# Two-layer graph kernel: packing of the last units on VectorE, another order of the head, and two streams three ticks apart

### What is the reference?

```python
support = x @ weight
mask = (adj != 0)
rank = jnp.cumsum(mask, axis=1)
deg = rank[:, -1:]
k = jnp.minimum(deg, 100.0)
pos = rank - (deg - k)
w = mask * jnp.where(pos > 0, 0.5 ** (k - pos), 0.0)
x = layernorm(x + w @ support + bias)
deg = jnp.clip(jnp.sum(adj, axis=1, keepdims=True) + 1.0, 1.0, None)
h = (adj @ x + x) / deg
z = relu(jnp.concatenate([x, h], axis=1) @ W + b)
out = layernorm(x + z / jnp.maximum(jnp.linalg.norm(z, axis=1, keepdims=True), 1e-12))
```

### What was edited?

GpSimd no longer casts the last four units: VectorE packs each in four copies of 512 elements (`pack`, after the copies of ticks 20, 22, 24 and 25), and `nat` keeps the order of `stage`. The first unit is loaded ahead of x, in four row pieces, and is turned piece by piece; the upper half of `sup` is made in two halves, with the steps that ScalarE had at the head moved to VectorE except the middle part. The streams stand three ticks apart, not five; `RING` is 8; the parameters are loaded earlier. The first three parts of `finish_layer0` come in one tick. `adjT` and the PSUM bank of a turned group are laid out in another order; the aggregations of 193 columns have 194. `xb`, `xT` and `t3` have no tiles of their own. In TensorE's program the first five ticks are written out, and the early aggregations of quarters 0 and 1 change places.

```diff
-RING = 7
+RING = 8
 TURNED = 4
+PARAMS_AT = 5
+PACKS = (20, 22, 24, 25)
+WHEN = {0: (0, 1, 2), 1: (3,), 2: (4,), 6: (6,), 7: (7,)}
 WRING = 4
 LAG = 3
-BEHIND = 5
+BEHIND = 3
 LEAD = 2
 STEPS = 2 * NB
 TICKS = STEPS + BEHIND
-ENDS = (NB - 1 + LAG + LEAD, NB - 1 + LAG + LEAD + BEHIND + 1)
+ORDER = (0, 1, 2, 3, 5, 4) + tuple(range(6, TICKS))
+ENDS = (NB - 1 + LAG + LEAD, NB - 1 + LAG + LEAD + BEHIND)
 PT = NB // 2
-XT0 = 6
+XT0 = 7
...
-        adjT = sb("adjT", [P, Q, NB, CH], BF16)
-        nat = sb("nat", [P, TURNED, QB, RT, P], BF16)
+        adjT = sb("adjT", [P, Q, QB, RT, QB, P], BF16)
+        nat = sb("nat", [P, TURNED, RT, QB * P], BF16)
         wts = sb("wts", [P, 2, WRING, CH], BF16)
         xs = sb("xs", [P, NB, D], F32)
-        xb = sb("xb", [P, NB, D], F32)
-        xT = sb("xT", [P, NB // 2, P], F32)
...
-        x1T = sb("x1T", [P, Q, 2, P], F32)
+        x1T = sb("x1T", [P, 2, 2, P], F32)
...
+        xT = t1[:, :, :].rearrange("p (k t) d -> p k (t d)", t=2)
         t2 = sb("t2", [P, NB, D], F32)
-        t3 = sb("t3", [P, RT, D], F32)
+        t3 = x1T[:, 0, :, :].rearrange("p k (t d) -> p (k t) d", t=2)
...
-        for m in range(TICKS):
+        for m in ORDER:
...
-            def load_part(h, landed):
-                n = slice(h * 2 * P, (h + 1) * 2 * P)
-                for r in range(2):
-                    sp.dma_start(stage[:, 0, 2 * r:2 * r + 2, n],
-                                 adj_v[0, QB - 1][:, 2 * r:2 * r + 2, n]).then_inc(landed, 16)
-
+            for r in range(RT):
+                sp.dma_start(stage[:, 0, r, :], adj_v[0, QB - 1][:, r, :]).then_inc(adj_first[r], 16)
             load_x(1)
-            load_part(1, adj_first)
-            load_part(0, adj_loaded[0])
             for u in range(1, len(units)):
                 q, k = units[u]
-                if u == 2:
+                if u == 3:
                     load_x(0)
-                if u == RING:
+                if u == PARAMS_AT:
...
-                sp.wait_ge(nat_ready, i + 1)
-                sp.dma_start_transpose(
-                    out=adjT[:, q, QB * k:QB * (k + 1), :].rearrange("p b (r n) -> p (b r) n", n=P),
-                    in_=nat[:, i, :, :, :].rearrange("p b r n -> p (b r n)")).then_inc(turned[i], 16)
+                sp.wait_ge(nat_ready, RT * (i + 1))
+                sp.dma_start_transpose(out=adjT[:, q, k, :, :, :].rearrange("p r b n -> p (r b) n"),
+                                       in_=nat[:, i, :, :].rearrange("p r n -> p (r n)")).then_inc(turned[i], 16)
...
-            def pack(i):
-                u = len(units) - TURNED + i
-                pool.wait_ge(adj_loaded[u % RING], 16 * (u // RING + 1) + (16 if u % RING == 0 else 0))
-                nc.gpsimd.tensor_copy(nat[:, i, :, :, :],
-                                      stage[:, u % RING, :, :].rearrange("p r (b n) -> p b r n", n=P)).then_inc(nat_ready, 1)
-
...
-            act.wait_ge(xT_done, 1)
-            nc.scalar.copy(xT[:, 4:8, :], acc[:, 2:4, :].rearrange("p a (b n) -> p (a b) n", n=P)).then_inc(xT_ready, 1)
-            act.wait_ge(sup_done, 1)
-            nc.scalar.activation(sup[:, PT:NB, 0:D], acc[:, 6:8, :].rearrange("p a (b d) -> p (a b) d", d=D),
-                                 ACT.Copy, scale=SUP_SCALE).then_inc(sup_hi, 1)
-            act.wait_ge(sup_left, 1)
-            nc.scalar.copy(sup[:, PT:NB, D:2 * D], left32[:, PT:NB, :]).then_inc(sup_mid, 1)
+            def sup_middle(h):
+                act.wait_ge(sup_left, h + 1)
+                nc.scalar.copy(sup[:, upper(h), D:2 * D], left32[:, upper(h), :]).then_inc(sup_mid, 1)
...
+                if tick == BEHIND + 1:
+                    weights(1, tick - BEHIND)
+                if tick == BEHIND:
+                    weights(1, 0)
                 if tick < STEPS:
                     weights(0, tick)
+                if tick == BEHIND - 1:
+                    sup_middle(0)
+                if tick == BEHIND:
+                    sup_middle(1)
...
-                    if tick == ENDS[q] + 2:
+                    if tick == ENDS[q]:
...
-                if tick >= BEHIND:
+                if tick > BEHIND + 1:
...
+            def pack(i):
+                u = len(units) - TURNED + i
+                wait_adj(dve, u)
+                for r in range(RT):
+                    nc.vector.tensor_copy(nat[:, i, r, :], stage[:, u % RING, r, :]).then_inc(nat_ready, 1)
...
-            for m in range(TICKS):
-                if m == 2:
-                    dve.wait_ge(sup_hi, 1)
-                    nc.vector.scalar_tensor_tensor(out=left32[:, PT:NB, :],
-                                                   in0=acc[:, 6:8, :].rearrange("p a (b d) -> p (a b) d", d=D),
-                                                   scalar=SUP_SCALE, in1=sup[:, PT:NB, 0:D],
-                                                   op0=ALU.mult, op1=ALU.subtract).then_inc(sup_left, 1)
-                if m == 3:
-                    dve.wait_ge(sup_mid, 1)
-                    nc.vector.tensor_tensor(sup[:, PT:NB, 2 * D:3 * D], left32[:, PT:NB, :], sup[:, PT:NB, D:2 * D],
-                                            ALU.subtract).then_inc(sup_ready, 1)
+            def sup_high(h):
+                bank = acc[:, 6 - 2 * h, :].rearrange("p (b d) -> p b d", d=D)
+                dve.wait_ge(sup_done, h + 1)
+                link(nc.vector.tensor_scalar(sup[:, upper(h), 0:D], bank, SUP_SCALE, None, ALU.mult))
+                nc.vector.scalar_tensor_tensor(out=left32[:, upper(h), :], in0=bank, scalar=SUP_SCALE,
+                                               in1=sup[:, upper(h), 0:D], op0=ALU.mult,
+                                               op1=ALU.subtract).then_inc(sup_left, 1)
+
+            def sup_low(h):
+                dve.wait_ge(sup_mid, h + 1)
+                nc.vector.tensor_tensor(sup[:, upper(h), 2 * D:3 * D], left32[:, upper(h), :], sup[:, upper(h), D:2 * D],
+                                        ALU.subtract).then_inc(sup_ready, 1)
+
+            for m in ORDER:
+                if m == BEHIND:
+                    dve.wait_ge(xT_done, 1)
+                    nc.vector.tensor_copy(xT[:, 4:8, :], acc[:, 2:4, :].rearrange("p a (b n) -> p (a b) n", n=P)).then_inc(
+                        xT_ready, 1)
+                    sup_high(0)
+                if m == BEHIND + 2:
+                    sup_high(1)
+                    sup_low(0)
+                if m == BEHIND + 1:
+                    sup_low(1)
...
-                for q in (1, 0):
-                    if ENDS[q] <= m < ENDS[q] + 8:
-                        finish_layer0(q, m - ENDS[q])
+                for q in (0, 1):
+                    for part in WHEN.get(m - ENDS[q], ()):
+                        finish_layer0(q, part)
                 if group_at(m) and not turned_by_dma(m):
                     q, bp = group_at(m)
                     bank = tmp_bank(("adj", q, bp))
-                    nc.vector.tensor_copy(adjT[:, q, 2 * bp:2 * bp + 2, :],
-                                          bank.bitcast(BF16).rearrange("p (k n) -> p k n", k=2)).then_inc(
+                    nc.vector.tensor_copy(adjT[:, q, bp // 2, :, bp % 2 * 2:bp % 2 * 2 + 2, :],
+                                          bank.bitcast(BF16).rearrange("p (r k n) -> p r k n", r=RT, k=2)).then_inc(
                         tmp_read[number[("adj", q, bp)] % 2], 1)
+                for i in range(TURNED):
+                    if m == PACKS[i]:
+                        pack(i)
...
+            def transpose_first():
+                banks = [tmp_bank(("adj", 0, NB // 2 - 1 - i)).bitcast(BF16) for i in range(2)]
+                halves = stage[:, 0, :, :].bitcast(BF16)
+                for r in range(RT):
+                    pe.wait_ge(adj_first[r], 16)
+                    for i in range(2):
+                        for k in range(2):
+                            j0 = (2 * (1 - i) + k) * P
+                            last = nc.tensor.transpose(banks[i][:, (2 * r + k) * P:(2 * r + k + 1) * P],
+                                                       halves[:, r, 2 * j0 + 1:2 * (j0 + P):2], ident16[:, :])
+                        if r == RT - 1:
+                            last.then_inc(tmp_full, 1)
...
-                        last = nc.tensor.matmul(agg[g][:, r, 0:PD + 1], adjT[:, g, b, r * P:(r + 1) * P],
-                                                ysp[:, b, 0:PD + 1], start=first, stop=(b == NB - 1),
+                        last = nc.tensor.matmul(agg[g][:, r, 0:PD + 2], adjT[:, g, b // QB, r, b % QB, :],
+                                                ysp[:, b, 0:PD + 2], start=first, stop=(b == NB - 1),
...
-            pe.wait_ge(ident32_ready, 1)
-            transpose_x(1, acc_bank(2)).then_inc(xT_done, 1)
             pe.wait_ge(consts, 1)
-            transpose_adj(0)
-            pe.wait_ge(w0_loaded, 32)
-            pe.wait_ge(xT_ready, 1)
-            support(1, acc_bank(6)).then_inc(sup_done, 1)
```

(98 more changed lines are left out.)

6 lines of the change are left out of this document (3 added, 3 removed).

### What does the profiler show before the change?

One profiled execution on the slowest core, in us unless ns is written; L12 is line 12 of the kernel. 1 busy time (PEld: TensorE's weight loads), 2 busy tenths in 40 slices (PEclk: granted clock), 3 DMA queues, 4 the chain that ended last, 5 costly groups with the idle time before them and its releaser, 6 DMA issues.

```text
span 110.2 us, 2369 instructions
## 1 busy us (share of the span) xinstructions
PE 92.9 (84%) x876; PEld 74.2 (67%) x876; DVE 58.5 (53%) x170; ACT 58.2 (53%) x126; POOL 25.8 (23%) x48
## 2 busy tenths in 40 slices
PE   0385699999999999999999979999999999996000
PEld 0283278877777877778677657678989899995000
DVE  1025127564534256995658031317368339999981
ACT  0605344397656656567758866634214208479640
POOL 6200000000000133677665100000000000367870
PEclk9999769999999999999999999999999999999955
DMA  2999999997999999999899600000000000000224
GB/s 60 297 309 334 381 387 386 388 358 267 387 386 388 386 388 387 387 379 150 192 211 179 144 3 0 6 0 0 0 6 0 0 0 0 6 0 1 47 52 94
DMA packets 22314, 20.23 MB, mean 184 GB/s; under 512 B 13600, under 2 KB 14624, under 8 KB 22304
## 3 DMA queue, kind: packets, MB, share of 16 engines
q1 hardware_dynamic: 22144, 20.06, 61.1%
q10 hardware_dynamic: 160, 0.03, 0.1%
HBM read 17.47 MB, written 0.52 MB: 163 GB/s over the span
## 4 chain that ended last, share of the span: by engine, by line
PE 72%; DVE 14%; DMA 4%; issue 4%; ACT 3%; SPq 1%; DVEq 0%
PE acc L862 18%; PE cnt L849 12%; PE cnt L851 12%; PE tmp L833 10%; PE acc L893 7%; PE cnt L893 5%; DMA stage<-in_adj_dram 4%; PE tmp L881 3%; DVE stats L443 3%; DVE t L567 2%; PE acc L907 2%; ACT wts L329 2%; PE tmp L872 1%; DVE t L578 1%; PE tmp L907 1%
## 5 line engine op out<-in xcount | busy, mean ns | idle before, releaser
L329 ACT ACTIVATE wts<-cnt 128x512 int16<-128x512 f32 x64 | 37.8, 597 | 23.9 <-PE cnt L851 23.4
L862 PEld LDWEIGHTS acc<-sup,wts 128*128 128x128 bf16 x256 | 23.2, 99 | 13.8 <-issue 0.5
L862 PE MATMUL acc<-sup,wts 128*128 128x192 bf16 x256 | 31.6, 248 | 0.0
L532 DVE COPY adjT<-tmp 128x1024 bf16<-128x1024 bf16 x24 | 16.5, 688 | 21.3 <-PE tmp L833 21.3
L849 PE MATMUL cnt<-adjT,rest 128*128 128x512 bf16 x60 | 23.2, 387 | 2.5 <-ACT wts L329 2.4
L851 PE MATMUL cnt<-adjT,suffix 128*128 128x512 bf16 x64 | 25.0, 391 | 0.0
L833 PE MATMUL tmp<-ident,stage 128*128 128x128 bf16 x192 | 15.5, 227 | 0.9 <-DMA stage<-in_adj_dram 0.9
L280 POOL TENSOR_TENSOR adjT<-adjT,ident 128x128 bf16<-128x128 bf16 x16 | 6.7, 449 | 39.7 <-PE cnt L851 39.7
L833 PEld LDWEIGHTS tmp<-ident,stage 128*128 128x128 bf16 x192 | 13.3, 103 | 2.4 <-issue 2.1
L284 POOL TENSOR_TENSOR small<-square,power 128x4 f32<-128x4 f32 (+1 forms) x4 | 4.2, 1056 | 35.3 <-DVE square L599 35.3
L893 PE MATMUL acc<-ysp,adjT 128*128 128x193 bf16 x128 | 12.4, 247 | 0.0
(11 more groups left out here) (98 smaller groups left out, 82.6 us busy)
## 6 DMA issues: line engine op xcount, KB each, us to landing
stage<-in_adj_dram SPq DMA_DIRECT2D x15, 1024.0 KB, 12.1
stage<-in_adj_dram SPq DMA_DIRECT2D x4, 256.0 KB, 4.1
xs<-in_x_dram SPq DMA_DIRECT2D x2, 256.0 KB, 5.6
out_dram<-xs SPq DMA_DIRECT2D x3, 128.0 KB, 2.0
out_dram<-xs SPq DMA_DIRECT2D x2, 64.0 KB, 1.7
wd<-in_L_gnn_W_dram SPq DMA_DIRECT2D x4, 16.0 KB, 8.8
adjT<-nat SPq DMA_TRANSPOSE x4, 6.2
wd<-in_L_gnn_weight_dram ACTq DMA_DIRECT2D x2, 16.0 KB, 3.6
```

Source lines behind the costliest of these rows:

```text
L329: nc.scalar.activation(wts[:, c, n % WRING, :].bitcast(I16), cnt[:, c, :], ACT.Relu).then_inc(w_ready[c], 1)
L532: nc.vector.tensor_copy(adjT[:, q, 2 * bp:2 * bp + 2, :], bank.bitcast(BF16).rearrange("p (k n) -> p k n", k=2)).then_inc(tmp_read[number[ ...
L862: last = nc.tensor.matmul(acc[:, c * RT + r, 0:PD], wts[:, c, n % WRING, r * P:(r + 1) * P], sup[:, b, :], start=(b == NB - 1 and r % 2 == ...
```

### How fast was the old version?

| | before |
|---|---|
| time, median of 2 runs | 112.64 us (111.64 to 113.64) |
| the profiled execution: time | 111.95 us |
| the profiled execution: span | 110.2 us |
| TensorE matmul (PE) busy | 92.9 us (84%) |
| VectorE (DVE) busy | 58.5 us (53%) |
| ScalarE (ACT) busy | 58.2 us (53%) |
| GpSimd (POOL) busy | 25.8 us (23%) |
| chain that ended last | PE 72%, DVE 14%, DMA 4%, issue 4%, ACT 3% |

### Faster or slower?

The edit cost 1.8% of the run time.

The changed kernel is slower: 114.68 us (median of 11 runs, 113.29 to 115.73) against 113.94 us (median of 10 runs, 111.64 to 115.6), and the ratio of the times is 1.0183 with a 95% interval of 1.0123 to 1.0243. The ratio, and every median from here on unless all runs are named, leaves out the runs that lie over 1.5% above the fastest of the same kernel in the same set of runs, six of the ten of the kernel before among them. So counted the kernel before took 112.3 us and the changed one 114.3 us, 2.0 us more, which agrees with the traced spans (110.2 and 112.0 us).

What follows compares the result with a forecast made beforehand. TensorE was taken to set the end from about 14 us, behind a chain of waits. 3.5 less 1.5, plus 0.5, less 0.3 gave 2.2 us off, with the clock 2.8: 109.8 us, range 106.3 to 113.5.

Steps and rivals of the forecast that it cites:

- I put the head at 3.5 us less: Kernel start: sup steps off ScalarE, second count near 9.3 us not 11.38, first weighing near 13 us; 3.5 us less.
- The 0.6 us that I added for the clock: Head: a little more gain if the granted clock, 0.62 before, holds there, bringing 2.2 us off to 2.8.
- The copies on VectorE: Last units' packing: 16 copies at 0.35 us, some 16 us of work in 12 us; TensorE waits about 1.5 us.
- the slow VectorE instruction beside GpSimd's cast: Last units' casts: the 2.12 us VectorE instruction for 256 elements goes along with GpSimd's 1.89 us casts.
- Closer streams: Near 65 us: streams closer together save a wait of about half a microsecond.
- The first final sums later by 0.3 us: End of kernel: first finished sums come about 0.3 us later against TensorE's end, a loss of 0.3 us.
- The way to the other side that I named: Last units' packing: copies cost 0.6 us, VectorE has 20 us, TensorE waits 5 us or more; about 115 us; slower 0.16.

### Why was the prediction wrong?

I predicted 109.8 us, 2.8 us less than before; the changed kernel took 2.0 us more (ratio 1.0183), and its traced span was 1.8 us longer. The largest error by far is one term: I put the head at 3.5 us less, and it was nothing.

Two marks divide the span in what follows: the first finish, where VectorE starts on the first quarter that is through layer 0 (44.06 us before, 46.12 us after), and the first final sum (90.86 and 92.94 us).

**The main cause of the measured outcome.** The kernel loses its time between these marks: it takes 46.8 us as before, though closer streams left it 1.97 us less work there. TensorE's waits between 50 and 70 us rose from 0.71 to 2.01 us, and they come with the new schedule of VectorE's finish of the first two quarters, three steps in one tick and the second quarter a tick sooner. With the old schedule and all else of the change kept, including VectorE's 16 copies, the kernel took 113.00 us against 114.16 on the same chip, and the waits fell from 2.01 to 0.61 us. A further 0.6 us of the span is the new order of the last aggregations, shown by the traces alone. The second large part is the first unit's loading in row pieces: with column halves in its place the changed kernel took 112.99 us and not 114.2 to 114.3, with a span 0.9 us shorter, and in a kernel that otherwise has only the closer streams, row pieces took the time from 112.48 to 113.56 us and the span from 110.7 to 111.7. This loss does not show at the first finish of the changed kernel, for it ate up what the rest of the new head had gained. The parts were put back one at a time; all together they were not tried.

**"I put the head at 3.5 us less": this step failed, it was nothing.** I had reasoned that the second count waits for ScalarE, so that taking sup off ScalarE moves it from 11.38 to 9.3 us and the first weighing from 15.23 to 13 us. They came at 10.43 and 16.03 us. I looked only at the engine named in that wait, and not at what the new first step needs. Before, the first group could be turned at 5.99 us, when half of the unit was there. A row piece holds a quarter of every block, so nothing can be counted before the fourth, and TensorE turned that one only at 7.89 us, after a wait of 1.76 us for the DMA; the first count started at 9.16 us. TensorE then waited 0.92 us more before 17.45 us, for a copy that stood on VectorE behind a step of sup; with that step moved behind the copy it was 0.55 us. At the first finish the head was 0.09 us later than before, once the 1.97 us of work that the closer stream does earlier are set against it. With column halves the first finish came 0.89 us earlier than with row pieces; so the rest of the rewritten head is worth about 0.8 us, not 3.5, and the row pieces spent it. Nor did column halves bring the forecast: the second count then came at 9.00 us, as I had said, but the first weighing still only at 15.17 us. TensorE now has two counts and two turned groups more to do ahead of that weighing, some 1.8 us of work by the starts in the trace (2 x 0.43 + 2 x 0.45); I had named the two counts and set the weighing at 13 us all the same. The 0.6 us that I added for the clock are not there either: the clock did hold (1.00 from 12 to 14 us, where it was 0.62), but nothing of it is left at the first finish.

**The copies on VectorE: size right, cause wrong.** I put each of the 16 copies at 0.35 us; four took 1.42 us where the engine was undisturbed, and the last four 2.13 us beside an instruction of GpSimd. I expected TensorE to wait about 1.5 us for the overfull VectorE, and the waits rose by 1.30. But I charged this to the copies and to the sum of work in six ticks. With the old schedule of the finish VectorE was still busy for 9.79 of 10 us and TensorE waited 0.61 us in 20. What counted was which step stood ahead of a step that TensorE needed soon: 0.85 us for the banks of quarter 1, and 1.05 us through ScalarE, which itself stood behind a late VectorE step. That the right size came of the wrong cause is luck. The copies are not acquitted altogether: with GpSimd casting again the time was 114.66 us and waits of the same size stayed (1.32 us after 50 us and 0.67 us just before), but there GpSimd's casts slowed VectorE's steps by about as much; in the kernel before the copies alone raised the waits from 0.71 to 1.03 us; and no run had the new schedule with neither load on VectorE, so the two may cost only together. I had also read the slow VectorE instruction beside GpSimd's cast (2.12 us) as a gain when it goes; it does go, and VectorE's own copies take its place. The Trainium skill, page "SBUF — State Buffer", section "SBUF: two separate sides", says that VectorE and GpSimd share one pair of ports, which the one that starts first holds for its whole instruction, and that this also concerns a VectorE step with two inputs in SBUF beside a GpSimd instruction that reads SBUF; the run with GpSimd's casts agrees, for such a step of 4 elements, started 0.37 us after a cast, took 1.54 us and ended with it (at 53.83 and 53.82 us), and one of the same size took 0.16 us after it.

**Closer streams: not shown.** I expected half a microsecond less. Put into the kernel before alone they gave 112.48 us against 113.37 on the same chip, ratio 0.9931 (0.9872 to 0.9991). But the kernel before took 112.1 to 112.5 us in the three other sets of runs, and in the traces the span is 110.7 us with closer streams and 110.2 us without. Whether they gain, and how much, stays open.

**The first final sums later by 0.3 us: right in kind, twice as large.** Eight matmuls now stand ahead of them. Put back behind, the first final sum came 0.61 us earlier and the traced span was 0.6 us shorter; the times of four runs do not show it.

**The sum once more, from the traces:** 0.1 us for the head, 1.3 us for the waits, 0.6 us for the first final sums and 0.1 us unexplained, less 0.3 us at the end, make the 1.8 us by which the span grew.

**The way to the other side that I named** gave nearly the measured time, 115 us, by a mechanism that did not occur: most copies cost 0.35 us and the last four 0.53 us, not 0.6, and TensorE's waits came to 2 us, not 5.

### What carries over to other kernels?

When a wait at the head names an engine, ask what the first consumer needs once that wait is gone: a transfer cut so that every piece holds a part of every block makes the consumer wait for the last piece, while pieces along the order of use let it start at the first. When steps are moved to an engine that is nearly full, the order of its steps against what the bounding engine needs next counts for more than the sum of its work; spread steps that nobody waits for, and check each for the buffer or bank that it holds. Undo the parts of a bundled change one at a time: here two losses of about 1 us each, and one of 0.6 us that only the traces show, lay under a single difference of 2.0 us. When a forecast moves a step of the bounding engine to an earlier time, count also the work that the change puts ahead of it.

### What did the runs show of the hardware?

- With the first unit in four row pieces (256 KB each, rows of 2 KB) the DMA moved less at the head than with four transfers of the same size in column halves (rows of 1 KB): from 2 to 8 us all queues together moved 242 GB/s in the changed kernel and 247 to 267 in the six other runs with row pieces, against 273 to 293 in the four with column halves (288 in the kernel before, 293 in the changed kernel with column halves). The longer rows did not help. Why was not found.
- The granted clock was 0.62 of full speed on average from 12 to 14 us in the kernel before, where TensorE stood idle 1.70 us before 11.38 us and 0.69 us before 12.67 us in waits for ScalarE, and 1.00 in the changed kernel, which was busy for 1.79 of those 2 us. From 13 to 15 us the kernel before was granted 0.50, the lower of the two levels (1.2 GHz). The changed kernel reached the first finish no earlier for its full clock.
- A VectorE step of 4 elements took 1.54 us beside a GpSimd cast of 2048 elements, ten times its 0.16 us, and a step of 256 elements 1.67 us, not 0.42. Four copies of 512 elements took 2.13 us beside a GpSimd instruction and 1.42 us otherwise.
